# Row maxima of attention by one instruction over two PSUM banks, with two banks for the transposed scores in place of three

### Which function is being tuned?

```python
q, k, v = split(layernorm(x) @ Wqkv.T)                   # 16 heads of 16
attn = einsum('gqd,gkd->gqk', q, k) / sqrt(16)           # per batch and head: 1024 x 1024
attn = softmax(attn, axis=-1)                            # minus the row's maximum, exp, over the sum
ctx  = einsum('gqk,gkd->gqd', attn, v)
out  = ctx @ Wproj.T + bproj
```

### What was edited?

Two banks hold the transposed scores instead of three, and four hold the row scores, as two pairs. VectorE takes the maximum of a query over all 1024 keys by one instruction that reads both banks of a pair. A row score waits for a free pair only where it is the first of the pair. The step that joined the two half maxima and negated them becomes a multiplication by -1. The sizes and the order of TensorE's work are the same.

```diff
-SCORE_BANKS = 3
-ROW_BANK, ROW_BANKS = 3, 3
+SCORE_BANKS = 2
+ROW_BANK, ROW_BANKS = 2, 4
...
-        MX = sb("MX", [P, MAX_UNITS], stack=att)
+        MX = sb("MX", [P, QH * TB], stack=att)
...
                 unit = q * MAX_UNITS + n
-                if unit >= ROW_BANKS:
-                    pe.wait_ge(max_taken, unit - ROW_BANKS + 1)
+                if unit >= ROW_BANKS and kh == 0:
+                    pe.wait_ge(max_taken, (unit - ROW_BANKS) // 2 + 1)
...
             def row_max(q, n):
-                dve.wait_ge(max_scored, q * MAX_UNITS + n + 1)
-                dve.tensor_reduce(MX[:, n:n + 1], ps[:, ROW_BANK + (q * MAX_UNITS + n) % ROW_BANKS, :], AX.X, ALU.max).then_inc(max_taken, 1)
+
+                if n % 2 == 1:
+                    unit = q * MAX_UNITS + n
+                    bank = ROW_BANK + unit % ROW_BANKS - 1
+                    dve.wait_ge(max_scored, unit + 1)
+                    dve.tensor_reduce(MX[:, n // 2:n // 2 + 1], ps[:, bank:bank + 2, :].rearrange("p k c -> p (k c)"), AX.X,
+                                      ALU.max).then_inc(max_taken, 1)

             def minus_maxima(q):
-                dve.wait_ge(max_taken, (q + 1) * MAX_UNITS)
-                dve.tensor_reduce(NM[:, :], MX[:, :].rearrange("p (a k) -> p a k", k=2), AX.X, ALU.max,
-                                  negate=True).then_inc(nm_red, 1)
+                dve.wait_ge(max_taken, (q + 1) * MAX_UNITS // 2)
+                dve.tensor_scalar(NM[:, :], MX[:, :], -1.0, 1.0, ALU.mult, ALU.mult).then_inc(nm_red, 1)
```

### What does the profiler show before the change?

One profiled execution on the slowest core, in us unless ns is written; L12 is line 12 of the kernel. 1 busy time (PEld: TensorE's weight loads), 2 busy tenths in 40 slices (PEclk: granted clock), 3 DMA queues, 4 the chain that ended last, 5 costly groups with the idle time before them and its releaser, 6 DMA issues.

```text
span 1830.4 us, 27304 instructions
## 1 busy us (share of the span) xinstructions
PE 1730.0 (95%) x8958; PEld 873.2 (48%) x8959; DVE 1261.5 (69%) x2453; ACT 937.9 (51%) x1848; POOL 512.4 (28%) x602
## 2 busy tenths in 40 slices
PE   4999999999999999999999899997999999989998
PEld 2123333233423333332265599653747464646995
DVE  2888888988788988889155533576676776764334
ACT  1057766777667776677833233245373636323331
POOL 2411110211111001110311566210616060634661
PEclk9589999999999999999999999998999999999999
DMA  5232223233212322220212322410000000043226
GB/s 108 35 59 29 43 24 59 36 40 54 36 35 25 59 36 36 35 36 1 93 64 98 107 90 91 136 47 29 1 30 1 14 14 23 0 161 104 93 89 198
DMA packets 63192, 103.80 MB, mean 57 GB/s; under 512 B 10737, under 2 KB 39538, under 8 KB 62834
## 3 DMA queue, kind: packets, MB, share of 16 engines
q1 hardware_dynamic: 53682, 80.24, 20.4%
q0 software_dynamic: 7680, 20.98, 3.7%
q10 hardware_dynamic: 1728, 1.27, 0.2%
HBM read 44.39 MB, written 23.07 MB: 37 GB/s over the span
## 4 chain that ended last, share of the span: by engine, by line
PE 76%; POOL 7%; DVE 6%; issue 5%; ACT 3%; DMA 1%; SPq 0%; DVEq 0%; POOLq 0%; ACTq 0%
PE ps L1136 14%; PE ps L1111 13%; PE ps L1124 12%; PE ps L1361 4%; PE ps L1091 3%; PE ps L1453 3%; PE ps L1313 3%; PE ps L1267 3%; PE ps L1443 3%; PE ps L1272 3%; DVE MX L1614 2%; PE ps L1371 2%; POOL experts_y L708 2%; POOL XR L703 2%; POOL G L752 1%
## 5 line engine op out<-in xcount | busy, mean ns | idle before, releaser
L845 ACT ACTIVATE PB<-ps 128x512 f32<-128x512 f32 x1024 | 544.3, 600 | 257.2 <-PE ps L1124 256.1
L1614 DVE TENSOR_REDUCE MX<-ps 128x1 f32<-128x512 f32 x1024 | 637.7, 681 | 34.2 <-PE ps L1111 29.1
L1111 PE MATMUL ps<-KS,QS 96*128 96x512 bf16 x1024 | 408.8, 401 | 1.8 <-DVE MX L1614 1.4
L1124 PE MATMUL ps<-QS,KS 99*128 99x512 bf16 x1024 | 346.0, 381 | 4.3 <-ACT PB L845 4.1
L1136 PE MATMUL ps<-PB,VQ 128*32 128x512 f32 x2048 | 275.7, 605 | 0.2
L1111 PEld LDWEIGHTS ps<-KS,QS 96*128 96x128 bf16 x1024 | 100.0, 98 | 327.8 <-DVE MX L1614 271.9
L1124 PEld LDWEIGHTS ps<-QS,KS 99*128 99x128 bf16 x1024 | 99.1, 98 | 133.4 <-ACT PB L845 67.6
L1361 PE MATMUL ps<-XRT,WT 128*128 128x128 f32 x1280 | 156.1, 275 | 3.0 <-DVE WT L1877 3.0
L1361 PEld LDWEIGHTS ps<-XRT,WT 128*128 128x128 f32 x1280 | 149.4, 192 | 3.5 <-issue 1.9
L622 POOL TENSOR_TENSOR HML<-R,zeros 128x512 bf16<-128x512 f32 x32 | 40.8, 1274 | 344.9 <-DVE R L1603 344.9
L630 POOL TENSOR_TENSOR VQ<-VS,zeros 128x512 f32<-128x512 f32 x16 | 20.3, 1270 | 308.3 <-PE ps L1136 254.2
(11 more groups left out here) (244 smaller groups left out, 2425.1 us busy)
## 6 DMA issues: line engine op xcount, KB each, us to landing
QS<-HML SPq DMA_DIRECT2D x96, 128.0 KB, 6.3
KS<-HML SPq DMA_DIRECT2D x96, 128.0 KB, 6.6
ARENA<-in_w_gu SPq DMA_DIRECT2D x16, 512.0 KB, 6.8
experts_x<-XS SPq DMA_DIRECT2D x16, 512.0 KB, 2.9
XS<-experts_y SPq DMA_DIRECT2D x16, 512.0 KB, 5.0
XIN<-in_x SPq DMA_DIRECT2D x16, 256.0 KB, 4.4
XB<-XNT SPq DMA_DIRECT2D x4, 1024.0 KB, 4.8
X<-in_x SPq DMA_DIRECT2D x4, 1024.0 KB, 9.9
```

What stands on the lines that cost most here:

```text
L845: act.activation(PB[:, ks % 2, m, :], ps[:, (step * QH + m) % SCORE_BANKS, :], ACT.Exp, scale=float(HD) ** -0.5).then_inc(exp_done, 1)
L1111: pe.matmul(ps[:, ROW_BANK + unit % ROW_BANKS, :], QS[0:ROWS, j, m, qt * P:(qt + 1) * P], KS[0:ROWS, j, m, kh * HALF:(kh + 1) * HALF], sta ...
L1124: pe.matmul(ps[:, n % SCORE_BANKS, :], KS[0:SROWS, j, m, kt * P:(kt + 1) * P], QS[0:SROWS, j, m, half * HALF:(half + 1) * HALF], start=Tru ...
L1614: dve.tensor_reduce(MX[:, n:n + 1], ps[:, ROW_BANK + (q * MAX_UNITS + n) % ROW_BANKS, :], AX.X, ALU.max).then_inc(max_taken, 1)
```

### What were the times without the change?

| what | value |
|---|---|
| median of three runs | 1833.4 us (1831.46 to 1833.43) |
| profiled execution: its own time, and its span | 1832.13 us, 1830.4 us |
| TensorE busy (matmul) | 1730.0 us, 95% |
| VectorE busy | 1261.5 us, 69% |
| ScalarE busy | 937.9 us, 51% |
| exponentials (L845, ScalarE) | 1024 of 600 ns, 544.3 us |
| row maxima (L1614, VectorE) | 1024 of 681 ns, 637.7 us |
| row scores (L1111, TensorE) | 1024 of 401 ns |
| transposed scores (L1124, TensorE) | 1024 of 381 ns |
| weighing of values (L1136, TensorE) | 2048 of 605 ns |

### Did it help?

The edit cost 7.2% of the run time.

| | before | after |
|---|---|---|
| median | 1833.41 us | 1965.59 us |
| ratio | | 1.0721 (95%: 1.0708 to 1.0734) |
| span of the profiled execution | 1830.4 us | 1961.9 us |
| exponentials, mean of one | 600 ns | 597 ns |
| row maxima | 1024 of 681 ns, 637.7 us | 512 of 1222 ns, 624.0 us |

What follows compares the result with a forecast made beforehand. It took TensorE to set the pace in the attention loop. Losses of 80, 12 and 4 us less 3 saved gave 93 us, a little taken off: 1918 us expected, range 1878 to 1950, slower at 0.90.

Steps and rivals of the forecast that it cites:

- sum of 93 us: Whole kernel: 80 for steps without side work, 12 with it, 4 for the last group, less 3 in the opening.
- TensorE sets the pace, and the maxima are not on the path: Attention loop: TensorE runs back to back, a step without side work every 2.84 us; VectorE's row maxima are off the chain.
- The saving on VectorE, put at 0.1 us per pair and 3 us in the opening: Opening, 76 maxima: one maximum over 1024 saves one start-up, 0.1 us per pair, about 3 us, counting there alone.
- A step without side work loses 0.55 us, 80 us in all: Attention loop, 145 bare steps: second score waits 0.5 us for an exponential, third some 0.05 us more; 80 us.
- Steps with side work lose only 0.15 us, 12 us in all: Attention loop, about 80 steps: 0.4 us or more of TensorE work between the two scores leaves perhaps 0.15 us, 12 us.
- The last group, without row scores, loses 4 us: Last four-head group of the attention, which has no row scores: loses about 4 us.
- "A little off" the sum of 93 us: Whole kernel: the forecast takes a little off 93 us, since bare steps are not all alike.
- The rival of the prediction: Row scores' waits for maxima are real limits; freed banks and 0.1 us per pair (480) win: 1800 us; faster 0.06.

### Why the prediction missed: the direction held, the price of a step with side work did not

The kernel went from 1833.4 to 1965.6 us. The main cause is the third bank of the transposed scores: taking it away alone, with the maxima left as they were, gave 1964.9 us. With two banks a score needs the bank of the score before the last, and that bank comes round only 1.07 to 1.13 us after the score that filled it: 0.42 to 0.48 us until the exponential starts, 0.60 us for it, 0.05 us until the next weights are loaded. The old order of a step puts just 0.65 us of TensorE work between some of the scores and the next but one, so a step gets about half a microsecond longer: 3.33 in place of 2.84 us without side work. With nothing altered in the changed kernel but the order of a step, so that more work lies between them, it took 1869.5 us; with two score banks, single maxima over four row banks and an order that puts still more between, 1846.1. So it is the distance and not the number of banks alone.

The prediction forecast 1918 us, at most 1950, from a sum of 93 us over the kernel before; the span grew by 131.5. Point by point:

- **TensorE sets the pace, and the maxima are not on the path.** Right. Before, weight loads of the row scores sat 271.9 us until a maximum ended, and yet the chain of waits from 400 to 420 us was TensorE alone. After, those waits are down to 51.7 us and the kernel is slower. They were waits that cost nothing: the first row score's load behind the weighing stood idle for the same 0.84 us in the kernel after, where the maximum that it needs had long ended.
- **The saving on VectorE, put at 0.1 us per pair and 3 us in the opening.** The maxima ahead of the loop took 46.6 us in place of 47.5, 0.9 us less. Singly a maximum over 512 takes 681 ns and one over 1024 takes 1222, which looks like 140 ns won. But back to back in the opening 64 single maxima took 38.35 us (0.599 each) and 32 joined ones 37.64 us (1.176 each): 0.02 us per pair, since the start of one instruction overlaps the end of the one before. The Trainium skill ("VectorE: DVE Perf Modes", the section on the TRN2 errata) has a cost of 120 cycles plus one per element at 0.96 GHz from PSUM to SBUF; the estimate from it is 658 and 1192 ns here, 125 ns less for a pair. The durations are near it, but the 125 ns do not show in the back-to-back rate, and the measurement decides.
- **A step without side work loses 0.55 us, 80 us in all.** Right in its mechanism and close in size: 0.49 us at the median, 3.33 in place of 2.84, and 74.4 us over 138 steps, 0.54 in the mean. Twenty of these steps lose about 0.97 us (3.81 us); they are those in which a ScalarE copy of the context stands between the exponentials, and with three banks they took the same 2.84 us as the others.
- **Steps with side work lose only 0.15 us, 12 us in all.** This is the step that failed. The 78 steps with 0.4 us of side work or more lose 0.49 us like the others, 40.0 us in all: 28 of the 38.5 us that the sum fell short. The prediction looked at one turn of a bank, from the fourth score to the second of the next step, and saw rightly that the side work covers it. The other turn, from the first score to the third, with 0.65 us between them, it had only for steps without side work, at 0.05 us more, and did not ask for it where the first wait is gone. In a step without side work the wait at the second score pushes the third so far back that it waits hardly again; take the first wait away and the second comes out in full. In the trace after, in a step with transposes of the context, the third score starts 1.13 us behind the first, after 0.32 us of idle TensorE, its weights loaded only then. The 14 steps with the transpose of the maxima, 0.11 us of work, are in neither count of the prediction and lost another 6.8 us.
- **The last group, without row scores, loses 4 us.** It lost 9.8 us over 18 steps, 0.49 us for the median step too.
- **"A little off" the sum of 93 us, since steps without side work are not all alike.** They are not, but in the mean they lost more than at the median, 0.54 and 0.49 us. The whole sum gave 1926 us, also too low.

The rival of the prediction, that freed row banks and joined maxima give back more than the exponential costs, did not come about in the order of before: with the row banks and maxima of before and two score banks the time is the same within its interval, 1964.9 and 1965.6 us. The pairs can become a limit of their own, though. With the whole change and an order in which the weighing parts a pair, the first row score of the next step waited for a maximum of 1.24 us, and the kernel took 1938.8 us with no exponential in the chain of waits from 440 to 452 us.

The Trainium skill ("Perfetto Trace Analysis", Optimization Strategy) says that a gap that repeats for a stretch on the engine that should be saturated can mean too little SBUF or PSUM for the next tile. The trace agrees: the 0.49 us that repeat in the 3.33 us step are a score that waits for a free PSUM bank.

### What carries over to other kernels?

Price a buffer taken away by its turn-around: measure from the trace the time from an instruction that fills it to the first that may fill it again (here 1.07 us), and compare that with the work that the program's order puts between the two, for every pair of uses in the loop, since removing one wait uncovers the next. Where the order can be changed, distance can stand in for a buffer: with the whole change and an order in between the kernel took 1869.5 in place of 1965.6 us. A large sum of waits on an engine's weight load is no price until the chain of waits has it.

### What was not expected of the hardware?

Maxima back to back ran at 0.599 us each (64 in 38.35 us) though one has a duration of 681 ns, so joining two instructions saved 0.02 us and not the 140 ns that the durations suggest. The granted clock of TensorE stayed 1.00, its level of 2.4 GHz, from 98 to 1049 us although the engine now idled in each step.
